# Graph layers and edge softmax: a sort spread over two layers, a 64-column ring for the softmax, and a last stage with loads ahead

### What is the reference?

```python
# x: (6250, 256); 200,000 first edges (src, dst), sorted by dst; 131,072 second edges (edge_index), unsorted
h = layernorm(x)
for W, b in three_layers:                     # deg and dinv come from dst, self loops included
    h = segment_sum((h @ W)[src] * (dinv[src] * dinv[dst])[:, None], dst) + b
x = x + h

z = layernorm(x)                              # read as 8192 rows by the second edges
f = (z @ W_gat).reshape(M, 4, 4)              # heads x experts; second edges get self loops too
a_src, a_dst = (f * att_src).sum(-1), (f * att_dst).sum(-1)
e = leaky_relu(a_src[src2] + a_dst[dst2], 0.2)
ee = exp(e - segment_max(e, dst2)[dst2])
alpha = ee / (segment_sum(ee, dst2)[dst2] + 1e-16)
agg = segment_sum(f[src2] * alpha[:, :, None], dst2) + b_gat
scores = layernorm(agg, ln_gamma, ln_beta).reshape(M, 4, 4).mean(1)
w = softmax over the two largest of the 4 scores, 0 elsewhere
out = x + sum(w[:, ei] * (gelu(z @ W1[ei] + b1[ei]) @ W2[ei] + b2[ei]) for ei in range(4))
```

### What was edited?

The second sort is cut in two halves of 512 columns, one beside layer 0 and one beside layer 1; the heap is kept in SBUF between them. The lists of the second edges are loaded in the stage that adds x. In the feed-forward stage GpSimd first scatters a_dst of each node to its first row; the gathers then fill a ring of four slots of 64 columns. VectorE scores each chunk, keeps a running maximum, scales and sums it with scans of 64 columns, and ScalarE takes the exponentials and issues the store of each chunk between its GELU steps. A carry over partitions, one fix row and one series of 49 gathers follow. The last stage has four buffers, three of which are loaded when the feed-forward results are stored, and the fourth when the ring is done.

```diff
-    spread = nc.dram_tensor("spread", (P * S2, 2 * H), f32).ap()
-    sums = nc.dram_tensor("sums", (P * S2, HE + H), f32).ap()
+    spread = nc.dram_tensor("spread", (P * S2, H), f32).ap()
+    sums = nc.dram_tensor("sums", (P * S2, HE + 2 * H), f32).ap()
...
-            FOLD = 4 if beside else 1
+            FOLD, from_col, to_col, checking = beside or (1, 0, C, False)
             HALVES = 4 * FOLD
-            TURNS = C // (SR * FOLD)
+            TURNS = (to_col - from_col) // (SR * FOLD)
...
+                        if beside:
+                            act.copy(heap_kept, heap)
...
-                        pe.matmul(heap, ident[:, :], starts[g][:, :], start=True, stop=True).then_inc(heap_set, 1)
+                        pe.matmul(heap, ident[:, :], heap_kept if from_col else starts[g][:, :], start=True, stop=True).then_inc(
+                            heap_set, 1)
...
+        SORT_PARTS = ((2, 0, C2 // 2), (2, C2 // 2, C2))
         for layer in range(3):
             load_layer(layer)
             project(f"_l{layer}", conv_out if layer else normed, D, scaled, weights=W_sb)
-            if layer == 0:
+            if layer < 2:
                 split_parts()
-                scatter_sorted(second, rank_place(), None, beside=True)
-                choose_way()
+                fold, from_col, to_col = SORT_PARTS[layer]
+                scatter_sorted(second, rank_place(), None, beside=(fold, from_col, to_col, layer == 0))
+                if layer == 0:
+                    choose_way()
                 back_to_x()
                 prepare_rows()
-                add_neighbours(0)
+                add_neighbours(layer)
             else:
-                add_neighbours(layer)
+                add_neighbours(2)
                 add_by_bf16_matrix()
...
+        CHUNK, SLOTS = 64, 4
+        CHUNKS = S2 // CHUNK
...
+        def fetch_out(sp, t):
+            to = out_slots[t % 4]
+            sp.dma_start(to[:, 0:SO, :], x1_v[:, t * SO:(t + 1) * SO, :]).then_inc(y_in[t % 4], 16)
+            for e in range(NE):
+                sp.dma_start(to[:, (1 + e) * SO:(2 + e) * SO, :],
+                             y_dram[e].rearrange("(b p) f -> p b f", p=P)[:, t * SO:(t + 1) * SO, :]).then_inc(y_in[t % 4], 16)
...
             @block.gpsimd
             def _(pool):
+                for n in range(NB):
+                    pool.indirect_dma_start(
+                        out=spread[:, :], out_offset=bass.IndirectOffsetOnAxis(ap=first_row[:, n:n + 1], axis=0),
+                        in_=node_feat[:, n, EW:EW + H], in_offset=None,
+                        bounds_check=at_first, oob_is_err=False).then_inc(pay_out, 16)
-                for r in range(S2):
-                    pool.indirect_dma_start(
-                        out=edge[:, r, :], out_offset=None, in_=table2[:, :],
...
+                for i in range(CHUNKS):
+                    if i >= SLOTS:
+                        pool.wait_ge(stored[i % SLOTS], 16 * (i // SLOTS))
+                        pool.sem_inc(paced2, 1)
+                    for r in range(CHUNK):
+                        c = i * CHUNK + r
+                        pool.indirect_dma_start(
+                            out=slot_of(i)[:, r, 0:EW], out_offset=None, in_=table2[:, :],
+                            in_offset=bass.IndirectOffsetOnAxis(ap=idx2_all[:, c:c + 1], axis=0),
+                            bounds_check=bound, oob_is_err=False).then_inc(arrived[i % SLOTS], 16)
...
             @block.vector
+                for i in range(CHUNKS):
+                    here_, cut = slot_of(i), slice(i * CHUNK, (i + 1) * CHUNK)
+                    dve.wait_ge(arrived[i % SLOTS], 16 * CHUNK * (i // SLOTS + 1))
+                    dve.tensor_copy(running[:, 0:1, :], running[:, CHUNK:CHUNK + 1, :])
+                    do(dve.tensor_tensor(edge_sum, here_[:, :, HE:EW], a_dst_of[:, cut, :], ALU.add))
+                    do(dve.scalar_tensor_tensor(edge_score, edge_sum, 0.2, edge_sum, ALU.mult, ALU.max))
+                    for h in range(H):
+                        last = dve.tensor_tensor_scan(column(running[:, 1:CHUNK + 1, :], h), apart[:, cut], column(edge_score, h),
+                                                      running[:, 0, h:h + 1], ALU.add, ALU.max)
...
+                    dve.tensor_tensor(up, up, running[:, 1:CHUNK + 1, :], ALU.subtract).then_inc(raw_ready, 1)
+                    dve.tensor_copy(here_[:, :, EW:SW], running[:, 1:CHUNK + 1, :])
+                    dve.wait_ge(exp_ready, i + 1)
...
+                    for f in range(EW):
+                        h = f // NE if f < HE else f - HE
+                        last = dve.tensor_tensor_scan(column(here_, f), column(up, h), column(here_, f),
+                                                      tail_sum[:, f:f + 1] if i else 0.0, ALU.mult, ALU.add)
+                    do(last)
+                    dve.tensor_copy(tail_sum, here_[:, CHUNK - 1, 0:EW]).then_inc(chunk_done, 1)
...
             @block.scalar
+                def weigh(i):
+                    if i:
+                        store_sums(act, i - 1)
+                    act.wait_ge(raw_ready, i + 1)
+                    act.activation(powers, powers, ACT.Exp).then_inc(exp_ready, 1)
+                beside_mlp = {-(-(65 + 83 * i) // 31): i for i in range(CHUNKS) if 65 + 83 * i <= 31 * (G7 * NE - 1)}
...
-        segment_scan("_max", H, lambda f: column(edge, HE + f), lambda f: column(maxed, f), apart, (ALU.add, ALU.max), -BIG)
-        move("_max", maxes.rearrange("(p c) f -> p c f", c=S2), maxed)
-        node_rows("_max", maxes, node_max, last_row, False)
...
-        node_rows("_pay", spread, node_pay, first_row, True)
-        move("_pay", far, spread.rearrange("(p c) f -> p c f", c=S2))
-        segment_scan("_far0", H, lambda f: column(far, f), lambda f: column(score, f), same, (ALU.mult, ALU.add), 0.0)
-        segment_scan("_far1", H, lambda f: column(far, H + f), lambda f: column(maxed, f), same, (ALU.mult, ALU.add), 0.0)
...
-        move("_sum", sums.rearrange("(p c) f -> p c f", c=S2), edge)
-        node_rows("_sum", sums, node_sum, last_row, False)
...
             @block.sync
             def _(sp):
...
-                fetch(0, 0, 0)
-                fetch(1, 1, 0)
-                turns_ahead(sp, PAIRS, body)
+                for t in range(G7):
                     sp.wait_ge(added, (t + 1) * A)
                     sp.sem_inc(paced, 1)
+                    if t < G7 - 1:
+                        sp.dma_start(out_v[:, t * SO:(t + 1) * SO, :], out_slots[t % 4][:, 0:SO, :]).then_inc(y_out[t % 4], 16)
+                    if t + 4 < G7:
+                        sp.wait_ge(y_out[t % 4], 16)
+                        sp.sem_inc(paced, 1)
+                        fetch_out(sp, t + 4)
```

More of the change, by code:

```diff
@@ L1446, in gnn_moe_kernel, with _ @@
         second = start_sort(1, edges[0], edges[1], E2, C2, False, place, at_end([C2, 4]))
+        zeros = place([S2 * H])
         with stage_of() as block:
-            filled = sem("filled")
+            filled, zeroed, cleared = sem("filled"), sem("zeroed"), sem("cleared")
+            @block.vector
+            def _(dve):
+                dve.memset(zeros, 0.0).then_inc(zeroed, 1)
             @block.sync
             def _(sp):
+                sp.wait_ge(zeroed, 1)
+                sp.dma_start(spread.rearrange("(p c) f -> p (c f)", c=S2), zeros).then_inc(cleared, 16)
                 fill_list(sp, second, filled)
+                sp.wait_ge(cleared, 16)
         def rank_place():
@@ L1572, in gnn_moe_kernel @@
         last_bias = place([D])
+        kept = Place(ARENA - 1024)
+        kept.at = second_cols
+        idx2_all, same, apart = kept([S2], u32), kept([S2]), kept([S2])
+        first_row, last_row, prefix_row = kept([NB], u32), kept([NB], u32), kept([1], u32)
+        all_same, nt1, nt2 = kept([1]), kept([NB]), kept([NB])
+        prefix_len = kept([1])
+        place = Place(3 * NB * D)
+        place.at = 2 * NB * D
+        here, prior_ = place([S2, 4]), place([S2, 4])
+        prefix = place([S2])
         with stage_of() as block:
@@ L1575, in gnn_moe_kernel @@
             x1_ready = sem("x1_ready")
+            list_in, bias_in = sem("list_in"), sem("bias_in")
             @block.sync
@@ L1594, in _, with do @@
             def _(dve):
-                dve.wait_ge(loads, want)
+                def do(ins):
+                    dve_step.done(ins, dve)
+                dve.wait_ge(bias_in, 16)
                 for n in range(NB):
                     last = dve.scalar_tensor_tensor(x_sb[:, n, :], x_sb[:, n, :], dinv[:, n:n + 1], last_bias, ALU.mult, ALU.add)
-                dve_step.done(last, dve)
+                do(last)
+                do(dve.tensor_scalar(nt1, counts[1][:, :], 0.0, SKIP, ALU.is_equal, ALU.mult))
+                do(dve.tensor_tensor(nt2, nt1, starts[1][:, :], ALU.add))
+                dve.tensor_copy(first_row, nt2)
+                do(dve.tensor_tensor(nt1, nt2, counts[1][:, :], ALU.add))
```

(170 more changed lines are left out.)

237 lines of the change are left out of this document (107 added, 130 removed).

### Where does the old version spend its time?

How to read it: one execution, slowest core, us unless ns; L and a number is a source line. 1 busy time by engine, 2 the same in 40 slices (tenths; PEclk the granted TensorE clock), 3 DMA queues, 4 the chain that set the end, 5 groups by cost and what they waited for, 6 DMA issues and landing times. The chain is left out here.

```text
span 7091.5 us, 112232 instructions
## 1 busy us (share of the span) xinstructions
PE 4942.9 (70%) x39621; PEld 3950.0 (56%) x39622; DVE 2821.7 (40%) x6916; ACT 2223.3 (31%) x3203; POOL 2205.6 (31%) x2226
## 2 busy tenths in 40 slices
PE   7357777576999999959999799994499995000000
PEld 5334444355888888848888688883466663000000
DVE  8766666585888888830000200002200000001545
ACT  1146555415443434343333433331222221000000
POOL 0100000002777777710000000000277777775220
PEclk9975555558999999979999899997599997555555
DMA  0123333402222222213333233333422221110016
GB/s 14 22 99 165 164 165 165 167 19 76 64 62 60 62 60 60 59 62 100 100 100 101 74 100 100 100 100 105 124 44 50 45 45 29 8 8 15 25 62 218
DMA packets 301645, 566.48 MB, mean 80 GB/s; under 512 B 81248, under 2 KB 214440, under 8 KB 293945
## 3 DMA queue, kind: packets, MB, share of 16 engines
q1 hardware_dynamic: 230330, 548.07, 23.7%
q0 software_dynamic: 71040, 14.79, 3.0%
HBM read 317.38 MB, written 245.65 MB: 79 GB/s over the span
## 5 line engine op out<-in xcount | busy, mean ns | idle before, releaser
L1262 PE MATMUL psum<-arena 128*128 128x256 bf16 x21609 | 2502.7, 274 | 97.1 <-DVE arena L1396 82.0
L1262 PEld LDWEIGHTS psum<-arena 128*128 128x128 bf16 x21609 | 2070.7, 98 | 338.7 <-issue 70.6
L1732 POOL DMA_INDIRECT arena<-table,arena x1024 | 1020.5, 997 | 2377.6 <-DVEq L147 2050.2
L684 POOL DMA_INDIRECT sorted<-arena x1024 | 1013.5, 990 | 1668.9 <-POOLq L682 1357.0
L1278 ACT COPY arena<-arena 128x1568 bf16<-128x1568 bf16 x588 | 871.6, 1498 | 1015.8 <-PE psum L1262 694.8
L981 ACT CAST arena<-psum 128x1568 f32 x392 | 574.7, 1466 | 427.5 <-PE psum L967 427.5
L1269 DVE TENSOR_TENSOR arena<-arena,psum 128x256 f32 (+1 forms) x147 | 61.8, 420 | 1522.5 <-PE psum L1262 1522.5
L1842 DVE TENSOR_TENSOR_SCAN arena<-arena 128x1024 f32<-128x1024 f32 x32 | 70.8, 2283 | 1449.5 <-PEq L150 1448.7
L960 PE MATMUL psum<-arena 128*128 128x196 bf16 x3136 | 618.1, 354 | 0.7 <-DVE arena L934 0.7
L1866 PE MATMUL psum<-ident,arena 128*4 128x128 f32 (+1 forms) x6 | 2.3, 375 | 845.6 <-DVE arena L1849 499.8
L1866 PEld LDWEIGHTS psum<-ident,arena 128*4 128x4 f32 (+1 forms) x6 | 0.5, 82 | 846.5 <-DVE arena L1849 500.2
(11 more groups left out here) (279 smaller groups left out, 5028.6 us busy)
## 6 DMA issues: line engine op xcount, KB each, us to landing
arena<-adjacency SPq DMA_DIRECT2D x588, 392.0 KB, 3.2
adjacency<-arena SPq DMA_DIRECT2D x49, 3136.0 KB, 8.9
y_dram<-arena SPq DMA_DIRECT2D x196, 128.0 KB, 1.7
arena<-y_dram SPq DMA_DIRECT2D x28, 896.0 KB, 11.2
table<-arena SPq DMA_DIRECT2D x21, 896.0 KB
sorted<-arena POOLq DMA_INDIRECT x1024
arena<-table,arena POOLq DMA_INDIRECT x1024
arena<-in_x_dram SPq DMA_DIRECT2D x2, 6144.0 KB
```

Of the source, the lines that this page charges most:

```text
L684: pool.indirect_dma_start(out=rows[:, :], out_offset=bass.IndirectOffsetOnAxis(ap=row_u[:, r:r + 1], axis=0), in_=stage[:, r, :], in_offse ...
L1262: last = pe.matmul(to, cells_bf[:, s_ * NB + c, :], part[:, c, :], start=c == 0 and i == 0, stop=c == NB - 1 and i == 2)
L1732: pool.indirect_dma_start(out=edge[:, r, :], out_offset=None, in_=table2[:, :], in_offset=bass.IndirectOffsetOnAxis(ap=idx2_all[:, r:r + 1 ...
```

### How long did it take before?

| | us |
|---|---|
| median of three runs (lowest, highest) | 7094.26 (7089.66, 7097.77) |
| the profiled execution, its own time | 7093.36 |
| span of the profiled execution | 7091.5 |
| scatters of the second sort, first and last start | 1714.8, 3039.2 |
| first and last gather of source rows, start | 5090.3, 6426.9 |
| last matmuls of the feed-forward part, start | 5951.1 |
| first step of the stage that makes the gates | 6922.6 |
| first load of the last stage issued | 6952.1 |

### Did it help?

Change in run time: -5.8%.

The changed kernel takes 6678.45 us (median of four runs, 6676.84 to 6685.31) against 7095.18 us for the kernel before in the same runs: a ratio of 0.9415, 95% interval 0.9399 to 0.9432. The span of the profiled execution, the slowest of the four, is 6683.5 us, 408 less than the 7091.5 of before.

A forecast was written before the change was run, and what follows sets the result against it. GpSimd's scatters were taken to bound layer 0 and TensorE layer 1, with TensorE bounding both after the split. The terms summed as 7094 - 40 + 10 - 385 - 50, about 5 off the x load: 6624 us, range 6560 to 6695.

The forecast's parts named there:

- sort over two layers, with what stands ahead of layer 0: Layers 0 and 1: halved scatters leave TensorE the bound, 2092 us against 1326 + 825; about 40 us gained after overheads.
- loads in the stage that adds x: Stage that adds x: about 5 us off the x load.
- spread scatters ahead of the first gather: Before the gathers: 49 a_dst scatters, 64 us, replace most of 55 us of list loading; gathers end about 10 us later.
- the gathers themselves, first to last start: Behind the feed-forward part: the gathers go on unchanged on GpSimd alone; no gain or loss counted.
- behind the last gather, with the gates: After the gathers: of 498 us about 100 stay, with 5 more in the gates; some 385 us gained.
- last stage: Final stage: 141 us falls to about 90, nearly set by VectorE, with four of seven groups loaded; 50 us gained.
- The step that failed: Feed-forward stretch: the claim that the gathers stay as they were on GpSimd, with no time change counted.
- The lead: Ahead of the gathers: 64 us of a_dst scatters replacing most of 55 us of list loading, about 10 us later.
- The way to a slower end: Ring: ScalarE holds GpSimd some 40 us at each of 12 turns, about 7105 us; chance of slower 0.03.

### Why was the prediction right, and which step of it failed?

The forecast was 6624 us in a range of 6560 to 6695, and the kernel took 6678. The direction and the main mechanisms hold, but one step was wrong and cost most of the 54 us; the range reached 71 us above the forecast and so took the miss in.

**The main cause.** The time fell because the edge softmax, which had stood behind the last gather, now lies beside the gathers and needs one series of 49 transfers behind them instead of three. From the last gather's start to the gates it is 104 us instead of 485. With the sort and the last stage put back, and so the ring of chunks as the main change, the kernel took 6769.4 us against 7092.3, 323 of the 416 us. When GpSimd had to wait for each chunk's sums before the next gathers, the kernel took 6891.7, 213 more; 48 of these were the first chunk's wait for ScalarE, so the overlap is worth about 165 net. The other 158 or so are argued from the traces, not isolated: two series of 49 transfers at 1.3 us make 127, and the moves and barriers between the old stages would be the rest.

**The terms, forecast and measured** (from the starts of the same operations in both traces; they add up to the spans' difference of 408, which is 9 less than that of the medians, as the changed kernel's trace is of its slowest execution):

| step | forecast, us | measured, us |
|---|---|---|
| sort over two layers, with what stands ahead of layer 0 | -40 | -33.5 (-44.3 in the layers, +10.9 ahead of them) |
| loads in the stage that adds x | -5 | -7.4 |
| spread scatters ahead of the first gather | +10 | +22.1 |
| the gathers themselves, first to last start | 0 | +43.9 |
| behind the last gather, with the gates | -385 | -379.8 |
| last stage | -50 | -53.3 |
| sum | -470 | -408 |

**The step that failed** is that the gathers "stay", that is, that GpSimd issues them at the old rate while VectorE works beside it; the forecast put this term at nothing and gave no row for it. They took 1390.9 us instead of 1347.0. Beside a busy VectorE the kernel before had the sort's scatters, which lasted 1.0 us, but VectorE's steps there are not runs of scans. Beside the 20 scans that sum a chunk, one transfer lasted 3.42 to 4.29 us, in each of 15 chunks, some 42 us above 15 transfers of 1.0. With these scans left out the gathers took 1346.7 us and the kernel 6633.1; with a pause behind each scan, and all work done, 1345.6 and 6641.3. So runs of scans without a pause held GpSimd's transfers, and that is nearly all of the 44 us. The Trainium skill, in SBUF — State Buffer, section Who interferes with whom, says that VectorE and GpSimd share a pair of SBUF ports as an exclusive lock, taken for a whole instruction, and that an instruction of VectorE with two SBUF inputs contends with a GpSimd instruction that reads SBUF, not with one that only writes it. The trace agrees in part: these scans, with two SBUF inputs, do hold a transfer. But one transfer was held over some nine to twelve scans of 0.29 us and not over one, the transfers that began in the first 1.9 us of a run were not held (0.99 to 1.18 us), and a pause between scans ended it. What the scans and the transfers contend for is shown by no run and stays open.

**The lead was mis-sized.** The 49 scatters of node values ahead of the gathers cost 64 us, as forecast, but the stages that they replace gave back only 42: from the table's store to the first gather it is 75.8 us instead of 53.8.

**Behind the last gather.** The forecast counted 498 us there, from 6424, and some 385 of them gained, though its own terms (about 100 to stay, 5 in the gates) leave 393. But the last gather starts at 6437.3, so there were only 485. What stays was sized well, 104 us, and 8 of these are a price of the loads ahead for the last stage: with those loads late it is 96.

**The sort.** That GpSimd's scatters bounded layer 0 and that TensorE would bound both halves held: TensorE is 0.96 busy in both, in 1017 and 1030 us for stretches forecast at 1046 with idle time. With the sort beside layer 0 alone the kernel took 6725.2 us, 47 more. What the forecast left out is the 10.9 us by which the layers start later; 9 of these lie where the zeroed spread tensor and its store now stand.

**The last stage.** VectorE sets it, 78 of 87 us, as forecast. With all loads inside the stage the kernel took 6714.5 us, 36 more: the stage was 42 us longer, and the part behind the last gather 8 shorter.

**The way to a slower end** was ScalarE holding GpSimd at the ring's turns. It didn't happen: in the line of the gathers GpSimd's only idle time is 0.3 us of issue per transfer, 312 us in all.

### What carries over to other kernels?

Work that waits for a long series of indirect transfers can go beside them in chunks; its price is read from the busy time of its engine behind the series, and its limit from whether the chunk's slot comes back before the series needs it. An engine's rate beside a busy neighbour must be taken from a stretch where the neighbour runs the same kind of instructions: the scatters beside the sort's steps lasted 1.0 us, and a gather beside a run of scans up to 4.29. When one engine bounds a stage, as GpSimd did in layer 0, and idles in the next, moving half of its work there can shorten both together: layers 0 and 1 took 1479 and 905 us, and take 1169 and 1168 now, 47 us less. Loads moved ahead of a stage can slow small transfers where they now lie: here they took 42 us out of the last stage and put 8 into the part before it.

### What did the runs show of the hardware that was not expected?

- A run of 20 scans of 64 columns without a pause held one indirect transfer of GpSimd for 3.42 to 4.29 us, to 0.87 or 0.88 us behind the last scan. It was the one that began 2.4 us or more behind the start of a run of 5.83 us; those that began in the first 1.9 us lasted 0.99 to 1.18 us. With a pause behind each scan, of some 0.13 us (8.34 against 5.83 us for 20), the transfers that began beside them lasted 0.99 to 1.15 us.
- Four scans of 1024 columns, 2.2 us each, lengthened the transfers beside them (the first to 2.67 us, the next three to 1.88) instead of holding one to their end. Four steps with a scalar and two tensors over 1024 columns (2.0 us each) let the first transfer through in 2.05 us and held the next for 5.72, to 0.88 us behind the last step; in the kernel with a pause behind each short scan, the same four steps let two through (2.05 and 1.68 us) and held the third for 3.74, again to 0.87 us behind the last. These rows are from the changed kernel's timeline:

```profile
5081.57 8.84 DVE L1838 TENSOR_TENSOR_SCAN arena<-arena 128x1024 f32<-128x1024 f32 x4 [70.34 <-DMA arena<-spread]
5084.98 1.88 POOL L1794 DMA_INDIRECT arena<-table,arena  x1 [0.30 <-issue]
5087.16 1.88 POOL L1794 DMA_INDIRECT arena<-table,arena  x1 [0.31 <-issue]
5093.21 8.10 DVE L1850 SCALAR_TENSOR_TENSOR arena<-arena 128x1024 f32<-128x1024 f32 x4 [0.16 <-DVE arena L1847]
5096.47 5.72 POOL L1794 DMA_INDIRECT arena<-table,arena  x1 [0.30 <-issue]
```

Why the long scans let every transfer through, and why a run of short ones lets the first ones through and holds a later one, was not tried and stays open.
